# Half of the weighted sums of 64 experts' rows as products with diagonals on TensorE

## What was changed

Of the eight rows of a token, those with k = 0, 1, 4, 5 stay with VectorE. For k = 2, 3, 6, 7 ScalarE first writes 16 diagonal matrices (the identity scaled by the weights of a tile and a k), and TensorE multiplies each with the tile of rows and adds the four products of a tile in PSUM; VectorE adds that sum to `h` by one addition a tile. All tiles are loaded in two halves. The diagonals stand ahead of the issue of the `b2_bc` load on ScalarE. TensorE runs six filler products after the last expert. The statistics of a tile come behind its last addition. `pad_out` is merged into `zero_out`.

```diff
@@ -318,7 +318,7 @@
         xg_in = [sem(f"xg_in{u}") for u in range(XG)]
         y_out = [sem(f"y_out{u}") for u in range(YB)]
         take_in = [sem(f"take_in{u}") for u in range(NT)]
-        take_half_in = sem("take_half_in")
+        take_half_in = [sem(f"take_half_in{u}") for u in range(NT)]
         g_in = [sem(f"g_in{u}") for u in range(3)]
         w1_in = [sem(f"w1_in{u}") for u in range(3)]
         w2_in = [sem(f"w2_in{u}") for u in range(3)]
...
@@ -344,14 +344,21 @@
 
 
 
-        adds = [(i, k) for _, i, k in sorted((K0 // 2 * i + k, i, k) for i in range(NT) for k in range(K0))]
-
+        BY_VECTOR, BY_TENSOR = (0, 1, 4, 5), (2, 3, 6, 7)
+        adds = [(0, 0), (0, 1), (0, 4), (0, 5)]
+        for i in range(1, NT):
+            adds += [(i, 0), (i, 1), (i - 1, K0), (i, 4), (i, 5)]
+        adds += [(NT - 1, K0)]
 
         finals = [(i + m, k) for i in range(0, NT, 2) for k in range(K1) for m in range(2)]
 
         def added(i, k):
 
             return 1 + adds.index((i, k))
+
+        def diag(i, n):
+
+            return xTs_all[:, (i * len(BY_TENSOR) + n) * P:(i * len(BY_TENSOR) + n + 1) * P]
 
         block = ctx.enter_context(nc.Block())
 
...
@@ -386,18 +393,19 @@
             load_block(shared_gu, shared_dn, sh_gu[:, :], sh_dn[:, :], shared_in)
             sp.wait_ge(zero_set, 1)
             sp.dma_start(y0.rearrange("(c p) d -> p c d", p=P), spread(zeros, 1, T * K0 // P)).then_inc(zero_out, 16)
-            sp.dma_start(listed[T * K0:WIDE].rearrange("(p c) -> p c", p=1), zeros[0:1, 0:P]).then_inc(pad_out, 16)
+            sp.dma_start(listed[T * K0:WIDE].rearrange("(p c) -> p c", p=1), zeros[0:1, 0:P]).then_inc(zero_out, 16)
             for e in range(E0):
                 load_expert(e)
             for u in range(YB):
                 sp.wait_ge(y_out[u], 16 * ((E0 - u + YB - 1) // YB))
 
-            for i, k, n, there in ((0, 0, K0 // 2, take_half_in), (0, K0 // 2, K0 // 2, take_in[0]),
-                                   *((i, 0, K0, take_in[i]) for i in range(1, NT))):
+            for i in range(NT):
                 if i == 3:
                     sp.wait_ge(wt_ready, 1)
-                sp.dma_start(acc_in[i][:, k:k + n, :],
-                             y0[i * P * K0:(i + 1) * P * K0, :].rearrange("(p k) d -> p k d", k=K0)[:, k:k + n, :]).then_inc(there, 16)
+                for half in range(2):
+                    ks = slice(half * K0 // 2, (half + 1) * K0 // 2)
+                    sp.dma_start(acc_in[i][:, ks, :], y0[i * P * K0:(i + 1) * P * K0, :].rearrange("(p k) d -> p k d", k=K0)[:, ks, :]
+                                 ).then_inc((take_half_in, take_in)[half][i], 16)
 
             for u in range(2):
                 sp.wait_ge(g_out[u], 16 * ((TILES1 + 1 - u) // 2))
...
@@ -444,7 +452,7 @@
             for c in range(4):
                 gather(c)
             pool_e.wait_ge(listed_out, 16)
-            pool_e.wait_ge(pad_out, 16)
+            pool_e.wait_ge(zero_out, 16 * 2)
             pool_e.wait_ge(first_ready, 1)
             pool_e.indirect_dma_start(window, None, listed.unsqueeze(1),
                                       bass.IndirectOffsetOnAxis(first_col[:, 0:1], 0),
...
@@ -611,6 +618,9 @@
 
 
             act.wait_ge(wt_ready, 1)
+            for i in range(NT):
+                for n, k in enumerate(BY_TENSOR):
+                    nc.scalar.activation(diag(i, n), ident, ACT.Copy, scale=wt8[:, i, k:k + 1]).then_inc(diag_ready, 1)
             act.dma_start(b2_bc, b2.partition_broadcast(P)).then_inc(b2_in, 16)
             roots(4, all_tiles)
             rows_turned(3, lambda i: i % 2)
...
@@ -880,6 +890,21 @@
                     pe.wait_ge(o_added, i - 1)
                 nc.tensor.matmul(ps[2 + i % 2][:, 0:D], pT[:, i, :], v1[:, i, :], start=True, stop=True).then_inc(o_mm, 1)
 
+            def combine(i):
+                for half in range(2):
+                    pe.wait_ge(diag_ready, len(BY_TENSOR) * i + 2 * half + 2)
+                    pe.wait_ge((take_half_in, take_in)[half][i], 16)
+                    for n in range(2 * half, 2 * half + 2):
+                        ins = nc.tensor.matmul(ps[4 + i][:, 0:D], diag(i, n), acc_in[i][:, BY_TENSOR[n], :],
+                                               start=(n == 0), stop=(n == len(BY_TENSOR) - 1))
+                ins.then_inc(comb_mm, 1)
+
+            pe.wait_ge(y_sb, E0)
+            keep_clock(7)
+            keep_clock(7)
+            keep_clock(7)
+            for i in range(NT):
+                combine(i)
             for i in range(NT):
                 turn1(3, i, i % 2)
             for i in range(NT):
...
@@ -1236,23 +1260,33 @@
             dve.wait_ge(late_in, 16 * 8)
             dve.wait_ge(bias_in, 16)
 
-            for i, k in adds:
-                if (i, k) == (0, 0):
-                    dve.wait_ge(take_half_in, 16)
-                elif (i, k) == (0, K0 // 2) or k == 0:
-                    dve.wait_ge(take_in[i], 16)
+            def weighted(i, k):
                 if k:
-                    dve.wait_ge(h2_ready, added(i, k - 1))
+                    dve.wait_ge(h2_ready, added(i, BY_VECTOR[BY_VECTOR.index(k) - 1]))
                 V.scalar_tensor_tensor(h[:, i, :], acc_in[i][:, k, :], wt8[:, i, k:k + 1], h[:, i, :],
                                        ALU.mult, ALU.add).then_inc(h2_ready, 1)
 
-                if i == NT - 1 and k >= K0 - NT:
-                    t = k - (K0 - NT)
-                    dve.wait_ge(h2_ready, added(t, K0 - 1))
-                    ins = stats_of(t, h[:, t, :])
-
-
-            link(ins)
+            def half_weighted(i, half):
+                dve.wait_ge((take_half_in, take_in)[half][i], 16)
+                weighted(i, BY_VECTOR[2 * half])
+                weighted(i, BY_VECTOR[2 * half + 1])
+
+            def combined(i):
+                dve.wait_ge(comb_mm, i + 1)
+                dve.wait_ge(h2_ready, added(i, BY_VECTOR[-1]))
+                V.tensor_tensor(h[:, i, :], ps[4 + i][:, 0:D], h[:, i, :], ALU.add).then_inc(h2_ready, 1)
+
+            half_weighted(0, 0)
+            half_weighted(0, 1)
+            for i in range(1, NT):
+                half_weighted(i, 0)
+                combined(i - 1)
+                half_weighted(i, 1)
+                dve.wait_ge(h2_ready, added(i - 1, K0))
+                stats_of(i - 1, h[:, i - 1, :])
+            combined(NT - 1)
+            dve.wait_ge(h2_ready, added(NT - 1, K0))
+            link(stats_of(NT - 1, h[:, NT - 1, :]))
             variances(all_tiles)
             reciprocals(4, all_tiles)
             for i in range(NT):
```

More of the change, by code:

```diff
@@ L296, in vit_tower @@
             log0_mm nmax_ready soft_done mask_ready pos_mm count_mm count_ready begin_mm first_ready one_ready low_ready high_ready disp_mm
-            slots_ready listed_ready listed_mm listed_set listed_out pad_out window_in window_ready window_mm rows_to_ready wt_ready pad_set s_gu s_silu s_hid s_dn s_res
+            slots_ready listed_ready listed_mm listed_set listed_out window_in window_ready window_mm rows_to_ready wt_ready pad_set s_gu s_silu s_hid s_dn s_res
             xT_mm xT_sb gu_mm silu_done hid_done y_mm y_sb
-            h2_ready scored o_added z_mm z_ready qk1_ready v1_mm vb_ready v1_ready sim_mm nm_ready p_done p_T
+            h2_ready diag_ready comb_mm scored o_added z_mm z_ready qk1_ready v1_mm vb_ready v1_ready sim_mm nm_ready p_done p_T
             pT_ready o_mm
@@ L309, in vit_tower @@
          log0_mm, nmax_ready, soft_done, mask_ready, pos_mm, count_mm, count_ready, begin_mm, first_ready, one_ready, low_ready, high_ready, disp_mm,
-         slots_ready, listed_ready, listed_mm, listed_set, listed_out, pad_out, window_in, window_ready, window_mm, rows_to_ready, wt_ready, pad_set, s_gu, s_silu, s_hid, s_dn, s_res,
+         slots_ready, listed_ready, listed_mm, listed_set, listed_out, window_in, window_ready, window_mm, rows_to_ready, wt_ready, pad_set, s_gu, s_silu, s_hid, s_dn, s_res,
          xT_mm, xT_sb, gu_mm, silu_done, hid_done, y_mm, y_sb,
-         h2_ready, scored, o_added, z_mm, z_ready, qk1_ready, v1_mm, vb_ready, v1_ready, sim_mm, nm_ready, p_done, p_T,
+         h2_ready, diag_ready, comb_mm, scored, o_added, z_mm, z_ready, qk1_ready, v1_mm, vb_ready, v1_ready, sim_mm, nm_ready, p_done, p_T,
          pT_ready, o_mm,
@@ L454, in _ @@
             pool_e.wait_ge(rows_to_ready, 1)
-            pool_e.wait_ge(zero_out, 16)
             sent = 0
@@ L1127, in _ @@
             link(V.tensor_scalar(place_row[:, :], place[:, :], P - 1, None, ALU.bitwise_and))
-            dve.wait_ge(zero_out, 16)
-            dve.wait_ge(pad_out, 16)
+            dve.wait_ge(zero_out, 16 * 2)
             V.tensor_tensor(one_chunk.rearrange("p i k c -> p (i k) c"), spread(con[:, C_ROW128:C_ROW128 + CHUNKS], 1, NT * K0),
```

## What the kernel has to compute

```python
y = jnp.einsum('ecf,efd->ecd', h, w_down).reshape(E * C, -1)
contrib = y[safe] * (flat_w * valid.astype(flat_w.dtype))[:, None]
routed = jax.ops.segment_sum(contrib, tok, num_segments=T)
...
return routed + shared
# the caller
h = h + _L0_ffn_ref(_layernorm(h, axis=-1), ...)
h = h + _L1_attn_ref(_layernorm(h, axis=-1), ...)
```

## The kernel as it stood

| what | value |
| --- | --- |
| time, median of 3 runs | 462.44 us (459.09 to 462.98) |
| the profiled execution: time, span | 462.57 us, 460.8 us |
| busy: TensorE, VectorE, ScalarE, GpSimd | 80%, 48%, 34%, 37% |
| last expert's matmuls end, last statistic of `h` ends | 264.9 us, 291.2 us |
| moved from 266 to 270 us, and from 272 to 273 us | 301 GB/s, 246 GB/s |
| moved from 282 to 283 us, and from 283 to 284 us | 246 GB/s, 0 GB/s |
| ScalarE, one activation of 64x128 | 269 ns |
| VectorE, one copy of 128x256 out of PSUM | 425 ns |
| VectorE, one weighted addition, one statistic, 128x256 | 480 ns, 420 ns |

### One profiled run, no edit

One profiled execution on the slowest core, in us unless ns is written; L12 is line 12 of the kernel. 1 busy time (PEld: TensorE's weight loads), 2 busy tenths in 40 slices (PEclk: granted clock), 3 DMA queues, 4 the chain that ended last, 5 costly groups with the idle time before them and its releaser, 6 DMA issues.

```text
span 460.8 us, 7508 instructions
## 1 busy us (share of the span) xinstructions
PE 369.1 (80%) x2330; PEld 324.4 (70%) x2330; DVE 221.3 (48%) x668; ACT 156.4 (34%) x531; POOL 172.4 (37%) x174
## 2 busy tenths in 40 slices
PE   8199997578699999999999900564179999999990
PEld 7148774467598988999999800534078999999980
DVE  1778994945268788544444418575510101101012
ACT  1149994412223332333333310353033233232310
POOL 4050000232577777544444420000345565555210
PEclk9589997959899999999999965686579999999996
DMA  7999961011789999999940065001399998998504
GB/s 231 379 324 269 281 177 39 24 49 31 213 272 281 292 295 297 288 279 285 301 150 32 34 244 227 0 2 46 124 361 350 360 315 315 325 331 314 207 2 137
DMA packets 45493, 97.70 MB, mean 212 GB/s; under 512 B 8932, under 2 KB 28355, under 8 KB 41102
## 3 DMA queue, kind: packets, MB, share of 16 engines
q1 hardware_dynamic: 32370, 50.68, 37.6%
q0 software_dynamic: 10736, 43.49, 27.7%
q10 hardware_dynamic: 2348, 3.05, 2.0%
HBM read 86.01 MB, written 16.27 MB: 222 GB/s over the span
## 4 chain that ended last, share of the span: by engine, by line
PE 65%; DVE 16%; DMA 9%; issue 3%; ACT 3%; POOL 1%; ACTq 1%; SPq 1%; DVEq 0%; POOLq 0%
PE bank L752 20%; PE bank L758 12%; PE bank L954 11%; PE bank L964 11%; DVE pool L1081 3%; DVE h L1246 2%; DMA pool<-rows,tok 2%; PE bank L686 2%; PE bank L723 2%; DMA rel_sb<-rel 2%; PE bank L658 2%; DMA wall<-y 1%; PE bank L825 1%; DVE pool L1133 1%; DVE stats L993 1%
## 5 line engine op out<-in xcount | busy, mean ns | idle before, releaser
L752 PE MATMUL bank<-xTs_all,wall 128*128 (+1 forms) x768 | 98.4, 278 | 1.1 <-issue 0.7
L752 PEld LDWEIGHTS bank<-xTs_all,wall 128*128 128x128 f32 x768 | 94.5, 194 | 5.0 <-issue 3.2
L435 POOL DMA_INDIRECT y<-yb,row x64 | 63.9, 998 | 51.7 <-DVE yb L1197 42.2
L758 PE MATMUL bank<-wall,hid 128*128 128x256 f32 x256 | 65.9, 380 | 0.4 <-DVE yb L1197 0.4
L954 PE MATMUL bank<-pool,wall 128*128 128x128 f32 x480 | 57.5, 279 | 0.0
L645 ACT ACTIVATE pool<-bank,b1j 128x128 f32<-128x128 f32 x120 | 34.2, 369 | 66.2 <-PE bank L954 65.8
L954 PEld LDWEIGHTS bank<-pool,wall 128*128 128x128 f32 x480 | 56.4, 196 | 0.1
L581 ACT ACTIVATE pool<-bank 64x128 f32<-64x128 f32 x68 | 18.3, 269 | 105.7 <-PE bank L752 105.3
L964 PE MATMUL bank<-wall,pool 128*128 128x256 f32 x240 | 54.1, 379 | 0.0
L1140 DVE TENSOR_TENSOR hid<-bank,pool 128x128 f32<-128x128 f32 x68 | 19.8, 291 | 64.2 <-ACT pool L583 63.4
L1387 DVE SCALAR_TENSOR_TENSOR pool<-bank,pool 128x256 f32<-128x256 f32 x15 | 6.4, 425 | 89.4 <-PE bank L964 89.4
(11 more groups left out here) (217 smaller groups left out, 488.8 us busy)
## 6 DMA issues: line engine op xcount, KB each, us to landing
wall<-gate_up SPq DMA_DIRECT2D x64, 384.0 KB
wall<-down SPq DMA_DIRECT2D x64, 96.0 KB
y<-pool SPq DMA_DIRECT2D x1, 4096.0 KB, 17.5
wall<-down SPq DMA_DIRECT2D x64, 64.0 KB
wall<-down SPq DMA_DIRECT2D x64, 32.0 KB
pool<-y SPq DMA_DIRECT2D x2, 1024.0 KB, 9.9
rows<-a ACTq DMA_DIRECT2D x2, 512.0 KB, 2.9
y<-yb,row POOLq DMA_INDIRECT x64, 6.6
```

The source lines that it names most:

```text
L435: pool_e.indirect_dma_start(y0, bass.IndirectOffsetOnAxis(row0[:, e:e + 1], 0), yb[:, e % YB, :], None, bounds_check=T * K0 - 1, oob_is_er ...
L752: ins = nc.tensor.matmul(ps[bank][:, tile(m)], gu[:, lo:lo + P], xT[k], start=(k == 0), stop=(k == KD - 1))
L758: ins = nc.tensor.matmul(ps[bank][:, 0:D], hid[:, u, tile(k)], dn[:, k * D:(k + 1) * D], start=(k == 0), stop=(k == 1))
```

## Forecast, written ahead of the run

TensorE bounds most of the kernel, but here loads and VectorE's sums do: landing 283.9 plus 2.4 gives 286.3 instead of 291.2; clock 0.3 offsets imperfect overlap 0.3. So 462.4 - 4.9 = 457.5 us, range 454.8 to 460.3.

## Measured

The kernel now needs 0.65% less time.

The kernel after the change took 458.36 us as the median of 20 runs, the kernel before 462.25 us beside it. The ratio is 0.9935 (95% interval 0.9911 to 0.9959), which is 3.0 us less (1.9 to 4.1). It compares the means of the fast runs, which leaves out two of the kernel before (465.14 and 1336.87 us), and not the medians, which lie 3.9 us apart. The profiled execution took 458.89 us with a span of 457.1 us.

The account below looks back on a forecast made before the run.

Parts of the forecast that it names:

- the gain of over 1%: Whole kernel: faster by over 1%, chance 0.53, against 0.42 for within 1% and 0.05 for slower by over 1%.
- a net 1.3 us later landing: Last tile load: 1.2 us sooner through the scatter, 2.5 us later through b2 traffic, so 283.9 instead of 282.6 us.
- VectorE bounds the stretch before, TensorE doesn't: Last expert to layer 1's first attention: TensorE idles; VectorE has some 8.5 us of work behind loads ending near 282.6.
- VectorE's new work: Same stretch: 16 sums, four PSUM additions and four statistics, 10.7 us in all, spread under the loads.
- What ends last would be the last half tile: End of the stretch: two sums, a statistic, the PSUM addition and its statistic, about 2.4 us behind the last landing.
- TensorE's last two products: Behind the last half tile's landing: under 1 us at half clock, fitting beside VectorE's two sums.
- The b2 load: Issued behind 16 diagonals, at about 270 not 265 us: last scatter 1.2 us sooner, tile loads 2.5 us longer.
- The last landing: End of the tile loads: near 282.6 us in the kernel before, 283.9 us after the change.
- a tail 0.2 shorter: The tail is the work behind the last half tile's landing, forecast at about 2.4 us.
- The higher clock at the transposes: Ahead of the transposes: products may lift the clock from 0.50, worth up to 0.9 us, of which 0.3 was counted.

## Looking back

### Why the forecast held, and where its steps were off

The forecast was 4.9 us less, 457.5 us, in a range of 454.8 to 460.3. The kernel took 458.36 us and was 3.0 us faster than before. That lies in the range, but the gain of over 1%, which was held to be the likeliest, did not come: it was 0.65%. The mechanism was right, and several sizes were off. Part of the nearness is luck: a net 1.3 us later landing, counted for the b2 load, never came, and 2.2 us that weren't counted (0.9, 0.6 and 0.7 below) came in its place.

**The main cause.** The kernel is 3.0 us faster (1.9 to 4.1) because half of the weighted sums left VectorE, whose serial work had set the end of this stage. From the landing of the last scatter (the last expert's rows written to memory) to the last statistic it took 20.54 us before and 15.76 us after the change; with the products on TensorE but loads of whole tiles 16.26 us, with the half-tile loads but all sums on VectorE 20.06 us. The products give 4.3 of these 4.8 us, the halves 0.5, with or without the products.

**VectorE bounds the stretch before, TensorE doesn't: right.** The loads had landed at 283.5 us and the last statistic ended at 291.2.

**VectorE's new work, put at 10.7 us: right.** From its first sum at 274.67 to the last statistic's end at 286.26 there are 11.6 us, of which it idled 0.98: 10.6 us.

**What ends last would be the last half tile: right, but not for the reason given.** I put two sums, a statistic, the PSUM addition and its statistic behind the landing, 2.4 us. It was 2.2 us (284.1 to 286.3), and its chain is TensorE's two products (1.12), the PSUM addition (0.42) and the statistic (0.44) with small gaps. Its sums ran beside the products and kept pace. With a quarter of VectorE's remaining sums left out, the end did not move against the last scatter's landing (15.8 us in both).

**TensorE's last two products, put under 1 us at half clock: too small, and saved by the clock.** They took 1.12 us, and at a granted clock of 1.00. At 0.50 they would have taken near 1.9 us, an estimate from the kernel with the b2 load issued ahead of the diagonals, where four products took 3.75 us at that clock. So by this estimate they fitted beside VectorE's two sums and its statistic (284.13 to 285.47) only because the clock was back at 1.00 from 279 us on.

**The b2 load: this step failed.** I had ScalarE issue it behind all 16 diagonals, at about 270 us, so that the last scatter would land 1.2 us sooner and the tile loads would take 2.5 us longer. It was issued at 265.56 us, 1.4 us behind the start of VectorE's last copy of an expert's row, when five of the diagonals had begun and eleven had not. So it did not go behind the last scatter but closer to its start: 0.7 us ahead of it, where it had been 2.0 us ahead before. The last scatter landed 6.3 us behind that copy, 0.6 later than before and not 1.2 sooner, and the tile loads met no b2 traffic. With b2 issued ahead of the diagonals it was 6.0 us. What a b2 load issued at 270 us would do to the scatter and to the tile loads, no run here shows. The Trainium skill (Perfetto Trace Analysis, DVE / Act Engine Instruction) has the sequencer push an activation into a queue and go on to the next instruction; the trace agrees, with the issue at 265.56 and the eleven later diagonals from 265.72 to 269.03.

**The last landing, taken at 282.6 us in the kernel before: mis-sized.** I read it off the windows, where bytes stopped moving. The last tile load of the kernel before was issued at 272.6 us and landed 10.9 us later, at 283.5. After, it is 274.3 + 9.8 = 284.1, while by the windows (98 GB/s in the microsecond from 283) the last bytes moved at about 283.2. The Trainium skill (DMA: Bandwidth & Descriptors, Anatomy of one DMA — SWDGE (gpsimd) path) gives a DMA issued on GpSimd's path a fixed cost of about 2.0 us, most of it the wait until the last byte is confirmed. For these loads, which SyncE issues, the traces show about 0.9 us behind the last bytes.

**The half-tile loads: a term that was missing.** From the first issue to the last landing it was 12.7 us before and 13.4 us after. Nearly all of this is one dip of about 2 us, to 283 and 295 GB/s; with whole tiles and the same products the rate in those microseconds was 401 to 451. With the half-tile loads alone, without products, the dip was there (307 and 274) and it was 13.4 us again.

Put together, on the clock of the trace before: 282.6 + 0.9 (landing behind the bytes) + 0.6 (scatter) + 0.7 (half loads) = 284.8 us, which is the measured 284.1 plus the 0.74 us by which that trace ran ahead. The forecast had 283.9. With a tail 0.2 shorter, the stage gained 4.2 us and not 4.9.

**The clock: half seen.** The higher clock at the transposes, which was forecast, goes with 0.37 us (last statistic to the next table load: 4.27 before, 3.90 after), where 0.3 was counted. Not foreseen was that the clock could be lower afterwards: in the profiled execution it was 0.50 from about 299 us on, and the chain from the exponentials to `w_row` (VectorE's last piece ahead of the second mixture) was 1.0 us longer (24.35 against 23.38). It was 23.05 us in two kernels whose clock stayed at 1.00 for over 7 us of that chain, one with the products and a filler on TensorE in the attention's idle time, one with all sums on VectorE and half-tile loads. Other kernels with the products had 23.4 to 24.0, so between nothing and about 1 us of the stage's gain is given back there.

**From the stage to the total.** The two profiled executions are 3.7 us apart: 0.7 ahead of the stage, 4.2 in it, 0.4 at the transposes, less 1.0 in the attention and 0.6 behind it. The 3.0 us (1.9 to 4.1) measured over the runs also hold the spread of all that is ahead of the stage, whose start lay between 260.8 and 266.0 us in eight traces. How much of the difference is which stays open.

### What to carry to other kernels

Moving work off an engine pays up to the next limit: find the landing of the last transfer and add what must stand behind it, rather than subtract busy time. Count a transfer as landed by its issue and its time to landing, not by where the bandwidth falls to nothing. A load written behind a row of activations can be issued while most of them are still to begin: here its place in the program delayed it by 1.3 us, and the row took 4.8. If it must stay clear of other traffic, it has to wait on something.

### What the runs showed of the hardware that was not expected

- ScalarE issued a transfer 1.3 us after its first diagonal began, with 11 of the 16 activations ahead of it in the program not yet begun.
- Eight loads of 512 KB in a row had a dip to 283 to 295 GB/s some 5 us behind the first issue; with two of 512 KB and three of 1 MB there was none (401 to 451 GB/s). It came with all sums on VectorE too (307 and 274 GB/s), so the products on TensorE don't cause it. Why the split does wasn't tried.
- The granted clock fell from 1.00 to 0.50 while TensorE was busy with the first products (0.73 over the microsecond from 275 us, 0.50 over the next), after it had idled from 270.1 to 274.7, and was back at 1.00 in the microsecond from 279. Six fillers ahead of that pause changed nothing in the stage.
